# Weight setup spread over more slots, attention output by eight matmuls a unit, and two down-projection banks

## What was changed

The setup's scans of the up and down matrices are taken every second slot (from slots 8 and 21) instead of in consecutive ones (from slots 5 and 10), and the exchanges move: context and w_out are exchanged by themselves, then up, then down. The first quarter of the gate matrix is loaded ahead of the small tables, and the norm scales are made after its scan. The last eight slots get their low halves from VectorE instead of from a matmul and a ScalarE copy, and the main loop's first TensorE steps no longer wait for the last two slots. The attention output uses one value tile that holds high and low halves side by side (66 columns), so a unit takes eight matmuls; VectorE then adds the two column groups. The low half of the values moves from VectorE to GpSimd, and ScalarE scales the context in place first. The down projection alternates between two PSUM banks. In SP's step the block that loads x and the context moves from second place to last.

```diff
-        o_ps = bk_qo[:, 352:352 + NR * 36].rearrange("p (h d) -> p h d", d=36)
+        o_ps = bk_qo[:, 0:NR * 68].rearrange("p (h d) -> p h d", d=68)
+        osum = bk_qo[:, 288:288 + NR * 34].rearrange("p (h d) -> p h d", d=34)[:, :, 0:KD]
+        accs = (bk_acc, bk_pt)
...
-        SEEN_AT = (0, 9, 14)
-        TOP_AT = (0, 11, 16)
-        SCALE_AT = (0, 13, 18)
-        EXCHANGE = ((PG, PG + 1), (PC, PU + 1), (PD, PD + 1))
+        SEEN_AT = (0, 4, 16, 29)
+        TOP_AT = (0, 6, 18, 31)
+        SCALE_AT = (0, 8, 20, 33)
+        SCAN_AT = (0, 8, 21)
+        EXCHANGE = ((PG, PG + 1), (PC, PO + 1), (PU, PU + 1), (PD, PD + 1))
...
+        def by_vector(t):
+            return is_wo(t) or t >= SLOTS - LAST          # LAST = 8
...
 # SP: this block moves from behind the step's first two transposes to its end
                 if tile_live(-7):
...
                     ge(sp, v_ready, b + kc + 7 - 4)
                     sp.dma_start(xt[par], x_rows[bass.ds(at, P), :]).then_inc(x_in[par], 16)
                     sp.dma_start(ct[par], ctx_rows[bass.ds(at, P), :]).then_inc(x_in[par], 16)
...
+            load_gate(0)                                  # ahead of the norm and angle tables
...
 # TensorE, attention output of a unit
                     for n in range(NR):
-                        last = three(o_ps[:, n, 0:KD], tile[:, n, :], tile[:, NR + n, :],
-                                     vh[:, u, :], vl[:, u, :], True, True)
+                        pe.matmul(o_ps[:, n, 0:2 * KD], tile[:, n, :], both[:, u, 0:2 * KD],
+                                  start=n == 0, stop=False, skip_group_check=True)
+                        last = pe.matmul(o_ps[:, n, 0:KD], tile[:, NR + n, :], both[:, u, 0:KD],
+                                         start=False, stop=n == NR - 1, skip_group_check=True)
...
+                if not live and b + c == 2:
+                    wait_lo(pe, SLOTS - 1)
                 if ffn_live(b, c - 2):
                     j = (c - 2) % J
+                    acc = accs[((c - 2) // 4) % 2]
                     if j == 0:
-                        ge(pe, yout_ready, b + c - 2)
+                        ge(pe, yout_ready, b + c - 2 - 4)
...
 # TensorE, setup
-            for i in range(SLOTS + 4):
+            for i in range(SLOTS + 2):
                 t = i - 4
-                if t >= 0 and not is_wo(t):
+                if t >= 0 and not by_vector(t):
...
-            pe.wait_ge(w_lo, 3 * TILES)
-            pe.wait_ge(w_lo_wo, KT)
+            for t in range(SLOTS - 4, SLOTS - 2):
+                wait_lo(pe, t)
...
 # ScalarE
+                    nc.scalar.activation(ct[par], ct[par], ACT.Identity, scale=FV).then_inc(vs_ready, 4)
+                    ge(act, vs_ready, b + kc + 4)
                     nc.scalar.activation(vpart[par][0][:, :, 0:HD], ct[par].rearrange("p (g d) -> p g d", d=HD),
-                                         ACT.Identity, scale=FV).then_inc(vhi_ready, 4)
+                                         ACT.Copy).then_inc(vhi_ready, 4)
...
 # GpSimd (+) takes this from VectorE (-)
+                if tile_live(1):
+                    nc.gpsimd.tensor_tensor(vpart[par][1][:, :, 0:HD], ct[par].rearrange("p (g d) -> p g d", d=HD),
+                                            vpart[par][0][:, :, 0:HD], ALU.subtract).then_inc(v_ready, 4)
-                    v.scalar_tensor_tensor(vpart[par][1][:, :, 0:HD], ct[par].rearrange("p (g d) -> p g d", d=HD), FV,
-                                           vpart[par][0][:, :, 0:HD], ALU.mult, ALU.subtract).then_inc(v_ready, 4)
...
 # VectorE
                 if unit(4):
                     ge(v, o_ready, b + kc - 3)
                     ge(v, ao_ready, b + kc - 4)
-                    v.reciprocal(rsum.unsqueeze(2), o_ps[:, :, HD:KD]).then_inc(rsum_ready, 1)
+                    v.tensor_reduce(osum, o_ps[:, :, 0:2 * KD].rearrange("p h (w d) -> p h d w", w=2), AX, ALU.add
+                                    ).then_inc(osum_ready, 1)
+                    ge(v, osum_ready, b + kc - 3)
+                    v.reciprocal(rsum.unsqueeze(2), osum[:, :, HD:KD]).then_inc(rsum_ready, 1)
...
-                for w, first in ((1, SEEN_AT[1] - 4), (2, SEEN_AT[2] - 4)):
-                    if first <= i < first + 4:
+                for w in (1, 2):
+                    q, odd = divmod(i - SCAN_AT[w], 2)
+                    if odd == 0 and 0 <= q < 4:
...
                 t = i - 4
-                if t >= 0 and is_wo(t):
+                if t >= 0 and by_vector(t):
```

More of the change, by code:

```diff
@@ L45 @@
 EARLY = 23
+LAST = 8
 GROUP = 8
@@ L127, in bass_xattn_ffn @@
         parts = [carve16(NQK * 4 * HD).rearrange("p (h w d) -> p h w d", w=4, d=HD) for _ in range(2)]
-        vpart = [[carve16(136)[:, 0:NK * KD].rearrange("p (g d) -> p g d", d=KD) for _ in range(2)]
-                 for _ in range(2)]
+        vboth = [carve16(NK * 68).rearrange("p (g d) -> p g d", d=68) for _ in range(2)]
+        vpart = [(both[:, :, 0:KD], both[:, :, KD:2 * KD]) for both in vboth]
         qkt = [carve16((NR + 1) * P).rearrange("p (h t) -> p h t", t=P) for _ in range(2)]
@@ L234, in bass_xattn_ffn @@
         w_lo = sem("w_lo")
-        w_lo_wo = sem("w_lo_wo")
+        w_lo_v = sem("w_lo_v")
         minus_ready = sem("minus_ready")
@@ L264, in bass_xattn_ffn @@
         o_ready = sem("o_ready")
+        osum_ready = sem("osum_ready")
         rsum_ready = sem("rsum_ready")
+        vs_ready = sem("vs_ready")
         ao_ready = sem("ao_ready")
@@ L369, in rounded, with lo_count, t_bank @@
             return min(t, WO_AT) + max(0, t - WO_AT - KT)
+        def by_vector(t):
+            return is_wo(t) or t >= SLOTS - LAST
+        def lo_count(t):
+            if by_vector(t):
+                return t - WO_AT + 1 if is_wo(t) else t - (SLOTS - LAST) + KT + 1
+            return rounded(t) + 1
         def wait_lo(eng, t):
[L373 to L376, removed]
+            eng.wait_ge(w_lo_v if by_vector(t) else w_lo, lo_count(t))
+        def t_bank(t):
+            return bk_acc if t == SLOTS - 1 else t_banks[t % 3]
         def slot(m):
@@ L440, in step @@
                                            ).then_inc(qkt_in[kc % 2], 16)
[L442 to L448, removed]
                 if tile_live(5):
@@ L503, in step @@
                                            ).then_inc(xq_in[((kc - 14) // 4) % 2], 16)
+                if tile_live(-7):
+                    par = ((kc + 7) // 4) % 2
+                    at = sp.snap(tile_rows(b, kc, -7)) if live else tile_rows(b, kc, -7)
+                    ge(sp, xn_ready, b + kc + 7 - 4)
+                    ge(sp, v_ready, b + kc + 7 - 4)
+                    sp.dma_start(xt[par], x_rows[bass.ds(at, P), :]).then_inc(x_in[par], 16)
+                    sp.dma_start(ct[par], ctx_rows[bass.ds(at, P), :]).then_inc(x_in[par], 16)
             row_major = "(n p) k -> p n k"
@@ L515, in load_ring, with load_gate @@
                 sp.dma_start(ring[q % 2], src).then_inc(ring_in[q % 2], 16)
+            def load_gate(q):
+                sp.dma_start(scan[0][:, 2048 * q:2048 * q + 2048].rearrange(rows_of, k=512),
+                             gate_w.rearrange(row_major, p=P)[:, 4 * q:4 * q + 4, :]).then_inc(gate_in[q], 16)
+            load_gate(0)
             sp.dma_start(norm_b[:, 0:NH, :].rearrange("p h d -> p (h d)"),
@@ L522, in _ @@
                 sp.dma_start(dst[:], src).then_inc(angles_in, 16)
-            for q in range(4):
-                sp.dma_start(scan[0][:, 2048 * q:2048 * q + 2048].rearrange(rows_of, k=512),
-                             gate_w.rearrange(row_major, p=P)[:, 4 * q:4 * q + 4, :]).then_inc(gate_in[q], 16)
+            for q in range(1, 4):
+                load_gate(q)
             for dst, src in ((mask, causal), (ident, eye32), (ident16, eye16)):
@@ L529, in _ @@
             early_steps(0, step)
-            load_ring(2)
             sp.dma_start(ctx_all.rearrange("p (b c) -> p b c", c=CK),
                          ctx_in.rearrange("b t c -> t b c")).then_inc(ctx_all_in, 16)
+            load_ring(2)
             sp.dma_start(wo_raw.rearrange(rows_of, k=512), w_out.rearrange(row_major, p=P)).then_inc(wo_in, 16)
@@ L588, in step @@
                     u, tile = (kc - 4) % 4, pt[(kc - 4) % 2]
-                    vh, vl = vpart[((kc - 4) // 4) % 2]
+                    both = vboth[((kc - 4) // 4) % 2]
                     for n in range(NR):
-                        last = three(o_ps[:, n, 0:KD], tile[:, n, :], tile[:, NR + n, :],
-                                     vh[:, u, :], vl[:, u, :], True, True)
+                        pe.matmul(o_ps[:, n, 0:2 * KD], tile[:, n, :], both[:, u, 0:2 * KD],
+                                  start=n == 0, stop=False, skip_group_check=True)
+                        last = pe.matmul(o_ps[:, n, 0:KD], tile[:, NR + n, :], both[:, u, 0:KD],
+                                         start=False, stop=n == NR - 1, skip_group_check=True)
```

(95 more changed lines are left out.)

## The program it belongs to

```python
x = x + attention(layernorm(x), ctx, ctx)      # RMS norm and rotary embedding of q and k, causal softmax,
                                               # out = attn @ v, then out @ w_out.T
y = layernorm(x)
def mx_linear(a, w): return mx_dequant(a) @ mx_dequant(w).T   # scale = max|block| / 448, fp8 and back
x = x + mx_linear(silu(mx_linear(y, gate_w)) * mx_linear(y, up_w), down_w)   # 512 -> 2048 -> 512
```

## Where the time went without the edit

| | us |
|---|---|
| median of 3 runs | 1369.55 (1368.49 to 1370.40) |
| profiled execution, its time | 1368.93 |
| its span in the trace | 1367.1 |
| TensorE matmul busy | 1228.1 (90%) |
| VectorE busy | 1110.2 (81%) |
| GpSimd busy | 1037.7 (76%) |
| ScalarE busy | 761.2 (56%) |

### One profiled run, no edit

How to read it: one execution, slowest core, us unless ns; L and a number is a source line. 1 busy time by engine, 2 the same in 40 slices (tenths; PEclk the granted TensorE clock), 3 DMA queues, 4 the chain that set the end, 5 groups by cost and what they waited for, 6 DMA issues and landing times.

```text
span 1367.1 us, 26049 instructions
## 1 busy us (share of the span) xinstructions
PE 1228.1 (90%) x7302; PEld 603.8 (44%) x7302; DVE 1110.2 (81%) x2190; ACT 761.2 (56%) x1593; POOL 1037.7 (76%) x966
## 2 busy tenths in 40 slices
PE   0345558999999999999999999999999999999997
PEld 0123334444444444444444444444444444444442
DVE  7998775888888888888888888888888888876553
ACT  1458875556656555555565555665655556553221
POOL 3659995888888888888888888888788878765552
PEclk9995667999999999999999999999999999999999
DMA  9816753666566656565566665566665576663222
GB/s 315 303 56 143 175 116 76 122 130 133 124 133 133 129 127 135 129 134 129 127 127 128 132 128 128 129 136 136 129 134 127 125 123 136 128 123 82 62 55 54
DMA packets 467286, 177.40 MB, mean 130 GB/s; under 512 B 431904, under 2 KB 436384, under 8 KB 466208
## 3 DMA queue, kind: packets, MB, share of 16 engines
q1 hardware_dynamic: 467232, 176.77, 58.0%
HBM read 55.05 MB, written 16.78 MB: 53 GB/s over the span
## 4 chain that ended last, share of the span: by engine, by line
PE 68%; POOL 9%; DVE 7%; issue 6%; ACT 4%; DMA 2%; SPq 2%; POOLq 0%; DVEq 0%; ACTq 0%
PE bk_gate L626 7%; PE bk_gate L627 7%; PE bk_gate L628 7%; PE bk_acc L626 7%; PE bk_up L628 7%; PE bk_up L627 7%; PE bk_up L626 7%; PE bk_acc L627 7%; PE bk_acc L628 7%; PE bk_row L626 2%; PE bk_row L627 2%; PE bk_row L628 2%; PE bk_s L600 2%; POOL area L821 2%; DVE area L1116 1%
## 5 line engine op out<-in xcount | busy, mean ns | idle before, releaser
L686 ACT ACTIVATE bk_ht<-area 128x512 f32<-128x512 f32 x128 | 77.0, 602 | 290.2 <-POOL area L836 290.2
L826 POOL TENSOR_TENSOR area<-area 128x512 f16<-128x512 f32 x128 | 148.2, 1158 | 102.1 <-ACT area L715 102.1
L821 POOL TENSOR_TENSOR area<-area 128x512 f32<-128x512 f32 x128 | 135.5, 1059 | 109.2 <-DVE area L977 109.1
L626 PE MATMUL bk_acc<-down_t,area 128*128 128x512 f16 x512 | 195.1, 381 | 6.3 <-DMA area<-area 6.2
L626 PE MATMUL bk_gate<-gate_t,area 128*128 128x512 f16 x512 | 194.8, 380 | 1.8 <-DVE area L995 0.7
L628 PE MATMUL bk_acc<-down_t,area 128*128 128x512 f16 x512 | 195.1, 381 | 0.0
L627 PE MATMUL bk_acc<-down_t,area 128*128 128x512 f16 x512 | 195.1, 381 | 0.0
L627 PE MATMUL bk_gate<-gate_t,area 128*128 128x512 f16 x512 | 194.6, 380 | 0.0
L628 PE MATMUL bk_gate<-gate_t,area 128*128 128x512 f16 x512 | 194.6, 380 | 0.0
L627 PE MATMUL bk_up<-up_t,area 128*128 128x512 f16 x512 | 194.0, 379 | 0.0
L626 PE MATMUL bk_up<-up_t,area 128*128 128x512 f16 x512 | 194.0, 379 | 0.0
(11 more groups left out here) (180 smaller groups left out, 2765.9 us busy)
## 6 DMA issues: line engine op xcount, KB each, us to landing
area<-in_x_dram SPq DMA_DIRECT2D x64, 256.0 KB, 2.8
area<-area SPq DMA_TRANSPOSE x576, 3.1
x_scratch<-area SPq DMA_DIRECT2D x32, 256.0 KB, 2.2
area<-x_scratch SPq DMA_DIRECT2D x32, 256.0 KB, 3.0
out_dram<-area SPq DMA_DIRECT2D x32, 256.0 KB, 2.2
gate_t<-in_L_ffn_gate_w_dram SPq DMA_DIRECT2D x4, 1024.0 KB, 10.3
up_t<-in_L_ffn_up_w_dram SPq DMA_DIRECT2D x1, 4096.0 KB, 17.4
down_t<-in_L_ffn_down_w_dram SPq DMA_DIRECT2D x1, 4096.0 KB, 18.9
```

What stands on the lines that cost most here:

```text
L626: pe.matmul(dst, lhs_hi, rhs_hi, start=start, stop=False)
L821: nc.gpsimd.tensor_tensor(blocks(hd), blocks(yq[(c - 1) % 2]), spread(hm[(c - 1) % 2], NB), ALU.mult).then_inc(hd_ready, 1)
L826: nc.gpsimd.tensor_tensor(hdp[:, 1, :], hd, hdp[:, 0, :], ALU.subtract).then_inc(hlo_ready, 1)
```

## Timing with the edit

The edit hardly moved the run time (+0.36%).

The changed kernel takes 1374.4 us (median of 6 runs, 1372.7 to 1376.0) beside 1369.1 us before (median of 6): ratio 1.0036, 95% interval 1.0023 to 1.0048. It is slower by about 5 us, where 25 us less was forecast.

What follows compares the result with a forecast made beforehand. The prediction took TensorE to bound the steady stage, with the setup ahead of it: 1369.5 us before, less 10.5 for attention output and 15 for the setup, gives 1344 us, range 1330 to 1357.

Steps and rivals of the forecast that it cites:

- TensorE sets the time: Steady stage of the main loop: TensorE is the limit, busy for all of 600 to 900 us.
- The slots of TensorE: Attention output: a matmul counts by its queue slot, not its 178 ns record; a unit goes from 0.31 to 0.22 us.
- Both have room, so I charge nothing: Main loop: VectorE's added reduction and the 128x128 pass moved to GpSimd cost 0, as both engines have idle time.
- 10.5 us come off: Attention output in the main loop: 0.09 us saved in each of 116 units outside the setup.
- The second down bank and the place of the loads, nothing each: Main loop: alternating down banks saves nothing, as TensorE does not wait there; moving SP's loads saves nothing either.
- The setup, 15 us: Before the first gate matmul: spread scans recover under half of GpSimd's 37.4 us waits; 15 us, including 1 us for earlier load and shorter drain.
- The way to slower that was named: Main loop: reduction before h's scale delays the next transposed block; TensorE waits 0.3 us a step, about 1382 us; slower 0.04.

## Looking back

### Why the prediction was wrong

The forecast was 1344 us (10.5 us from shorter attention output, 15 us from the setup); measured were 1374.4 us beside 1369.1 before. The main cause: in the main loop a tile (a sequence of 128 rows, four steps) takes 36.14 us instead of 35.75, because a loop through GpSimd, ScalarE and VectorE, not TensorE, now sets the pace. 29 tiles cost 12.7 us more, and the setup's 7 us do not cover that. With the low half of the values put back on VectorE the kernel took 1362.4 us, with the reduction and the eight matmuls taken out instead 1364.3 us; with both put back, and banks and loads too, 1356.4 us.

- **"TensorE sets the time" in the kernel before: right.** From start to start its matmuls leave no gap there, and their slots add up to the measured tile.
- **The slots of TensorE: right.** Twelve narrow matmuls in 0.31 us were to become eight in 0.22 us, with 28 ns estimated for a wide one; the trace has 0.22 us (216.47 to 216.69 us) and 29 ns.
- **"Both have room, so I charge nothing" for VectorE's reduction of the attention output and GpSimd's subtraction for the low half of the values: the step that failed.** It took a share of busy time (VectorE 260 us of 300, GpSimd 245) for slack. The idle time of both lies in the other steps of a tile; in the one long step, where the layernorm and rounding of a tile fall together, work follows work from engine to engine. The two additions, 0.43 us for one reduction and 0.42 for the subtraction, both stand there, and TensorE, which had no gap before, waits about 0.6 us a tile. With both out of that loop a tile took 35.69 us, 0.45 less: they do not cost their full 0.85 us. Where VectorE took back a pass of 1.17 us a tile, it was busy 9.5 us more of 300 and the kernel was 12 us faster; leaving that pass out altogether shortened a tile by 0.06 to 0.14 us, so most of it stands outside the loop.
- **"10.5 us come off": it could not be collected.** TensorE's slots before add up to about 35.8 us a tile (156 wide matmuls of 0.216 us, four attention outputs of 0.31, four score groups of 0.22), the measured tile; with 0.22 instead of 0.31 the sum is about 35.45. With eight matmuls, no reduction and the low half of the values on VectorE as before, the tile still took 35.69 us, and with that low half left out too, 35.55 us. In that last kernel the chain of waits still passes TensorE by, so the other engines' loop was at most 0.2 us shorter than TensorE's work before the change. TensorE "busy for all of 600 to 900 us" says who led, not by how much; and as its records overlap, such a row hides gaps of up to 0.16 us too. I estimate from this that at most 0.2 x 29 = 6 us were there to win, for work that cost nothing in the loop.
- **The second down bank and the place of the loads, nothing each: right for the two together.** Undone together, they moved 1362.4 to 1362.3 us; neither was undone alone, and TensorE did not set the pace by itself in that kernel.
- **The setup, 15 us: right in kind, too high for this kernel.** The main loop starts 7.7 us earlier. With only the setup changed it starts 11.1 us earlier and the kernel takes 13 us less than before. Two things keep it down. The scans of the last matrix ran from 65 to 82 us, ahead of the first softmax pass (97 us); they now run from 88 to 112 us, among the softmax passes, which begin at 81 us. VectorE is busy 19.6 us of 20 from 90 to 110 us, GpSimd loses there and in the next 20 us 5.5 of the 7.4 us that it gained before, and its waits for VectorE fell only from 37.4 to 32.6 us. That it was the scans and not the attention steps that filled VectorE was not run by itself. And the rest of the change acts in the setup too, where the early attention steps run: with all of it put back the main loop starts at 206.29 us instead of 209.70.
- **The way to slower that was named** was close to this one: the reduction before the scale of h on VectorE, and TensorE waiting. It had TensorE wait for the next transposed block; in the trace TensorE waits for VectorE to release the gate bank instead, and GpSimd's subtraction has a part in it too. It was priced at 0.3 us a step, with 4% for slower; measured are 0.1 us a step.

### What to carry to other kernels

An engine that is busy all the time does not say how far behind it the next limit is. Before charging nothing for work moved to another engine, follow the chain of waits of the other engines through the longest step of the period, and compare its length with the period: here two additions of 0.85 us inside it cost 0.45 us a tile, and a pass of 1.17 us that stood mostly outside cost 0.14 us at most, on the busier engine. Work taken off the leading engine is worth at most that margin.

### What the runs showed of the hardware

A matmul of 66 columns took hardly more of TensorE's queue than one of 33: from start to start 29 ns against 25 to 26 (medians from 300 to 1015 us), four of each in 0.22 us. The Trainium skill ("TensorE: Matmul & The Clock Gate", section "Wait — 56ns, not 53.3ns?") says that start-to-start does not fall below about 25 ns however small N (the columns) is; the 25 ns of the narrow ones agree.

After a setup in which the granted clock was 0.50 in whole windows (the level of 1.2 GHz; from 90 to 110 us in the changed kernel, with TensorE busy 9.0 us of 20), the first gate matmuls of the main loop followed each other by 0.43 us, and then, at 2.4 GHz, by 0.22. Both kernels pay this: in the kernel before, the first eight are 0.40 to 0.43 us apart.
